# Line sweeps of a nine-tap convolution: shared pads and one run of 268 columns for each product

## What was changed

The four images of a group stand in one flat buffer at a pitch of 68 (64 elements and four zeros), so that the zeros behind one image are those ahead of the next. `hi` and `lo` are buffers of their own. Each product reads 268 columns (4 x 68 - 4) in one run and writes 268 columns of PSUM; 12 of them are between the images and are not read. There are three runs of nine products, w_lo x hi, w_hi x hi, w_hi x lo, all into the same sums, and VectorE reads them straight from PSUM, without the copy and the addition.

```diff
+    PITCH = W + PAD
+    COLS = NI * PITCH - PAD
...
-        parts = [sb(f"prop_parts{s}", [P, 2, NI, W + 2 * PAD], F32R) for s in range(NG)]
-        hi = [t[:, 0, :, :] for t in parts]
-        lo = [t[:, 1, :, :] for t in parts]
+        parts = [[sb(f"prop_{n}{s}", [P, NI * PITCH + PAD], F32R) for s in range(NG)] for n in ("hi", "lo")]
+
+        def images(flat):
+            return flat.rearrange("p (i w) -> p i w", w=PITCH)[:, :, 0:W]
+        hi, lo = ([images(t[:, PAD:PAD + NI * PITCH]) for t in part] for part in parts)
...
-        ps = [ctx.enter_context(nc.psum_tensor(f"prop_ps{s}", [P, 2, NI, W], F32)) for s in range(NG)]
-        sums = [sb("prop_sum", [P, NI, W])] * NG
+        ps = [ctx.enter_context(nc.psum_tensor(f"prop_ps{s}", [P, CH], F32)) for s in range(NG)]
+        conv = [images(t[:, 0:NI * PITCH]) for t in ps]
...
-                            for k in range(TAPS):
-                                pe.matmul(ps[s][:, 1, :, :], w_lo[:, d % 2, k * P:(k + 1) * P], hi[s][:, :, k:k + W],
-                                          start=(k == 0), stop=False, skip_group_check=True)
-                            pe.wait_ge(s_lo[s], t + H * d)
-                            for k in range(TAPS):
-                                mm = pe.matmul(ps[s][:], w_hi[:, d % 2, k * P:(k + 1) * P], parts[s][:, :, :, k:k + W],
-                                               start=False, stop=(k == TAPS - 1), skip_group_check=True)
+                            for w, part in ((w_lo, 0), (w_hi, 0), (w_hi, 1)):
+                                if part == 1:
+                                    pe.wait_ge(s_lo[s], t + H * d)
+                                for k in range(TAPS):
+                                    mm = pe.matmul(ps[s][:, 0:COLS], w[:, d % 2, k * P:(k + 1) * P],
+                                                   parts[part][s][:, k:k + COLS], start=(w is w_lo and k == 0),
+                                                   stop=(part == 1 and k == TAPS - 1))
...
-                            dve.tensor_copy(sums[s][:], ps[s][:, 1, :, :]).then_inc(s_sum[s], 1)
-                            dve.wait_ge(s_sum[s], 2 * t + (2 * LINES * d - 1))
-                            dve.tensor_tensor(sums[s][:], ps[s][:, 0, :, :], sums[s][:], ALU.add).then_inc(s_sum[s], 1)
-                            dve.wait_ge(s_sum[s], 2 * t + 2 * LINES * d)
-                            dve.scalar_tensor_tensor(line(d, s, t), sums[s][:], 0.0, line(d, s, t), ALU.max,
+                            dve.scalar_tensor_tensor(line(d, s, t), conv[s], 0.0, line(d, s, t), ALU.max,
                                                      ALU.add).then_inc(s_new[s], 1)
```

More of the change, by code:

```diff
@@ L174, in layer1 @@
         s_conv = [sem(f"p_conv{s}") for s in range(NG)]
-        s_sum = [sem(f"p_sum{s}") for s in range(NG)]
         s_new = [sem(f"p_new{s}") for s in range(NG)]
@@ L229, in _ @@
                 act.wait_ge(s_zero, 1)
-                for line_part in hi + lo:
-                    for side in (0, PAD + W):
-                        act.activation(line_part[:, :, side:side + PAD], zero[:], ACT.Copy).then_inc(s_edge, 1)
+                for t in parts[0] + parts[1]:
+                    gaps = t[:, 0:NI * PITCH].rearrange("p (i w) -> p i w", w=PITCH)[:, :, 0:PAD]
+                    act.activation(gaps, zero[:], ACT.Copy).then_inc(s_edge, 1)
+                    act.activation(t[:, NI * PITCH:NI * PITCH + PAD], zero[:, 0, :], ACT.Copy).then_inc(s_edge, 1)
                 def split(d):
@@ L242, in round_line @@
                 def round_line(d, t, s):
-                    act.activation(hi[s][:, :, PAD:PAD + W], line(d, s, t), ACT.Copy).then_inc(s_hi[s], 1)
+                    act.activation(hi[s], line(d, s, t), ACT.Copy).then_inc(s_hi[s], 1)
                 for d in range(4):
@@ L282, in rest_of_line @@
                     dve.wait_ge(s_hi[s], t + (1 + H * d))
-                    dve.tensor_tensor(lo[s][:, :, PAD:PAD + W], line(d, s, t), hi[s][:, :, PAD:PAD + W].bitcast(F32),
+                    dve.tensor_tensor(lo[s], line(d, s, t), hi[s].bitcast(F32),
                                       ALU.subtract).then_inc(s_lo[s], 1)
```

## What the kernel has to compute

```python
def _conv1d(x, w):
    return jax.lax.conv_general_dilated(x, w, window_strides=(1,), padding=((PAD, PAD),), dimension_numbers=('NCH', 'OIH', 'NCH'))

def _propagate(x, w, axis, reverse):
    xm = jnp.moveaxis(x, axis, 0)
    if reverse:
        xm = xm[::-1]
    def step(prev, cur):
        new = cur + jax.nn.relu(_conv1d(prev, w))
        return (new, new)
    _, outs = jax.lax.scan(step, xm[0], xm[1:])
    res = jnp.concatenate([xm[:1], outs], axis=0)
    ...
x = _propagate(x, w_down, 2, False)
x = _propagate(x, w_up, 2, True)
x = _propagate(x, w_right, 3, False)
x = _propagate(x, w_left, 3, True)
...
# K = 9, PAD = 4; in the program:
x = x + _L1_conv_ref(_gn(x), L1_conv_w_down, L1_conv_w_up, L1_conv_w_right, L1_conv_w_left)
```

## Where the time went without the edit

| | |
|---|---|
| time, median of 3 runs (lowest, highest) | 7667.14 us (7666.75, 7667.16) |
| the profiled execution: its own time, its span | 7653.07 us, 7651.2 us |
| products of the sweeps, first and last start (L271) | 2334.9 us, 3992.9 us |
| TensorE busy, whole span | 6347.1 us (83%) |
| VectorE, ScalarE, GpSimd busy | 5561.5, 3302.6, 4288.8 us |
| granted TensorE clock, 2500 to 3400 us | 1.00 |

### Its profile

One profiled execution on the slowest core, in us unless ns is written; L12 is line 12 of the kernel. 1 busy time (PEld: TensorE's weight loads), 2 busy tenths in 40 slices (PEclk: granted clock), 3 DMA queues, 4 the chain that ended last, 5 costly groups with the idle time before them and its releaser, 6 DMA issues. The chain is left out here.

```text
span 7651.2 us, 100763 instructions
## 1 busy us (share of the span) xinstructions
PE 6347.1 (83%) x21099; PEld 3361.7 (44%) x21099; DVE 5561.5 (73%) x12732; ACT 3302.6 (43%) x6248; POOL 4288.8 (56%) x3936
## 2 busy tenths in 40 slices
PE   4999999999997999999985877777777777776653
PEld 2444444444446888888872322322222222222221
DVE  6999999999984555566674377777767676776667
ACT  3666666666662111122211244444444444444444
POOL 3888888888870000100002277777777777777774
PEclk9999999999998999999997988899889888887655
DMA  4444444444442000000003377777777777777767
GB/s 176 154 162 168 151 150 160 150 152 158 152 152 85 0 3 0 0 0 0 0 0 123 107 211 219 210 222 206 214 209 210 214 211 208 212 220 214 207 198 278
DMA packets 412698, 1121.53 MB, mean 147 GB/s; under 512 B 60372, under 2 KB 192290, under 8 KB 370914
## 3 DMA queue, kind: packets, MB, share of 16 engines
q0 software_dynamic: 187200, 629.56, 28.3%
q1 hardware_dynamic: 225064, 488.13, 18.4%
HBM read 989.00 MB, written 128.46 MB: 146 GB/s over the span
## 5 line engine op out<-in xcount | busy, mean ns | idle before, releaser
L1187 POOL DMA_INDIRECT d_ring<-corner_table,d_idx_now x2304 | 2383.6, 1035 | 806.7 <-issue 457.7
L1507 DVE SCALAR_TENSOR_TENSOR d_mix<-d_ring,d_w_now,d_mix 128x128 f32<-128x128 f32 x6912 | 1943.9, 346 | 862.6 <-ACT d_mix L1250 830.0
L1250 ACT ACTIVATE d_mix<-d_ring,d_w_now 128x128 f32<-128x128 f32 x2304 | 909.9, 400 | 1655.0 <-DMA d_ring<-corner_table,d_idx_now 1551.3
L917 POOL TENSOR_TENSOR X<-X 128x512 f32<-128x512 f32 x1024 | 1304.4, 1288 | 395.1 <-DVE X L959 395.1
L1352 PE MATMUL d_ps_s<-small,d_mix 128*128 128x128 f32 x2304 | 622.7, 348 | 827.9 <-DVE d_mix L1507 825.2
L275 PE MATMUL prop_ps<-prop_parts,prop_w_hi 128*128 128x512 f32 x4536 | 1180.0, 405 | 0.0
L959 DVE TENSOR_TENSOR_SCAN X<-X,m_pB 128x512 f32<-128x512 f32 x896 | 1133.9, 1271 | 1.8
L830 PE MATMUL m_pY<-X,small 128*128 128x512 f32 x2048 | 1013.8, 592 | 0.0
L1352 PEld LDWEIGHTS d_ps_s<-small,d_mix 128*128 128x128 f32 x2304 | 337.4, 153 | 1467.2 <-DVE d_mix L1507 1201.7
L275 PEld LDWEIGHTS prop_ps<-prop_parts,prop_w_hi 128*128 128x128 f32 x4536 | 821.6, 189 | 188.4
L243 ACT ACTIVATE prop_parts<-X 128x256 fp32r (+1 forms) x512 | 276.5, 541 | 1382.5 <-DVE X L299 1382.0
(11 more groups left out here) (220 smaller groups left out, 7099.2 us busy)
## 6 DMA issues: line engine op xcount, KB each, us to landing
X<-c_scratch SPq DMA_DIRECT2D x256, 1024.0 KB, 4.9
corner_table<-d_tT SPq DMA_DIRECT2D x512, 128.0 KB
d_ring<-corner_table,d_idx_now POOLq DMA_INDIRECT x2304, 3.7
X<-in_x SPq DMA_DIRECT2D x8, 2048.0 KB, 23.4
m_res<-in_x SPq DMA_DIRECT2D x64, 256.0 KB, 5.1
x_scratch<-m_res SPq DMA_DIRECT2D x64, 256.0 KB, 2.0
X<-x_scratch SPq DMA_DIRECT2D x8, 2048.0 KB, 9.5
prop_x<-x_scratch SPq DMA_DIRECT2D x8, 2048.0 KB, 11.7
```

Source lines behind the costliest of these rows:

```text
L917: pool.tensor_tensor(hc[:, n % NHC, :], h[:, n, :], Cb[:, n, :], ALU.mult).then_inc(s.HC, 1)
L1187: pool.indirect_dma_start(out=ring[:, m % RING, :], out_offset=None, in_=flat, in_offset=bass.IndirectOffsetOnAxis(ap=idx_now[:, m:m + 1], ...
L1250: act.activation(R[:, k % 3, t, :], ring[:, m % RING, 0:P], ACT.Copy, scale=w_now[:, par, 4 * m:4 * m + 1]).then_inc(s_r0, 1)
L1507: dve.scalar_tensor_tensor(R[:, k % 3, t + j, :], ring[:, m % RING, corner * P:(corner + 1) * P], w_now[:, par, 4 * m + corner:4 * m + cor ...
```

## Measured

Slower: a run takes 0.66% more time than it did.

The kernel got slower: 7714.83 us (median of 8 runs, 7708.5 to 7717.47) against 7664.0 us (7658.56 to 7670.56), a ratio of 1.0066 with a 95% interval of 1.0055 to 1.0077. That is 51 us more, and outside the range of the prediction (7540 to 7690).

A forecast was written before the change was run, and what follows sets the result against it. The prediction took TensorE's products in the line sweeps as the bound: 0.15 us less a unit times 504 units, 77 us, and with the turns 80 us less. It gave 7587 us, range 7540 to 7690.

The forecast's parts named there:

- TensorE sets the pace, and VectorE's steps are worth nothing: Line sweeps: TensorE has no idle time; the two VectorE steps removed, 0.42 us each, gain nothing inside a sweep.
- The few us for the turns of the sweeps: Turns of the sweeps: removing the two VectorE steps saves perhaps 3 us in all.
- The clock: TensorE products in the sweeps: bare columns counted at 2.4 GHz, 107 ns for 256 and 213 ns for 512.
- The price of a product: TensorE in the sweeps: one run of 268 columns takes about 115 ns, a unit of 27 takes 3.11 us, not 3.26.
- a price on each run of 64 columns: Sweep products: time above the bare columns, 14 and 28 ns, is about 3.4 ns a run for both shapes.
- a price of the nine more products: Each sweep unit: nine more weight loads stay hidden as long as a load fits under 115 ns.
- The strongest way to the other side: Sweep products: surcharge per column, not per run; 268 columns cost 126 ns, unit 3.41 us, kernel 7740 us; slower had 0.20.
- A weight load that can't go faster than 121 ns: Sweep products: such a load leaves a unit at 3.27 us and the time unchanged; within 0.2% had 0.12.

## Afterwards

### Why the prediction was wrong

**TensorE sets the pace, and VectorE's steps are worth nothing: right.** The prediction said that the chain over VectorE and ScalarE hides under the other group's products. VectorE lost 427 us of busy time, and the wait for TensorE's sums ahead of its step grew from 0.76 to 1.9 us. The unit followed TensorE's products alone, in the strided sweeps too (3.36 us at 3801 us). The few us for the turns of the sweeps were right in size: TensorE's idle time in the sweeps fell by 3 us.

**The clock: no part in it.** The granted clock is 1.00 from 3000 to 3400 us in both kernels, the 2.4 GHz level.

**The price of a product: wrong, and this is the step that failed.** The prediction took the time over the bare columns (14 ns of 121 for 256 columns, 28 of 241 for 512) as a price on each run of 64 columns, 3.4 ns (its own numbers give 3.5), and so gave 115 ns to one run of 268. It put a surplus on columns, and a price of the nine more products, at nothing. Two sizes that have their runs in proportion to their columns can't tell a price of runs from one of columns. Measured: 256 columns cost 122.2 ns in four runs and 119.1 in one, and 512 cost 232.2 in one run where eight took 241. A run is thus worth 1.0 to 1.3 ns, about a third of what was assumed. The rest stays however contiguous the read is: from 256 to 512 columns in one run a column costs 0.442 ns in place of the bare 0.417, and 5.9 ns are left on each product with its one run. By these 268 columns take 124.4 ns; 124.8 was measured.

**The main cause of the 51 us** is that the change buys a cheap thing with two dear ones: 324 multiplied columns of padding a unit, and nine more products, for 81 runs. Two kernels that lie between the two take the steps one by one:

| step, per unit | unit after it | change |
|---|---|---|
| the kernel before: 18 products, 108 runs, 6912 columns | 3.26 us | |
| nine more products, with the same runs and columns | 3.30 us | +0.04 |
| one run a product in place of four (81 fewer) | 3.21 us | -0.09 |
| 268 columns in place of 256 (324 more): the changed kernel | 3.37 us | +0.16 |
| all | | +0.11 |

Over 504 units 0.11 us make 55 us, less 3 at the turns: 52, and the sweeps grew by 51.3. The times of the kernels go the same way: with the nine more products alone the ratio to the kernel before was 1.0028 (7676.52 us), with one run of 256 columns it was 0.9961 (7625.2 us; this kernel leaves part of the convolution out), and the changed kernel has 1.0066. So the 12 columns between the images are worth about 80 us in 13608 products, and without them the change would have gained some 0.4%. The step to nine more products has the shorter VectorE chain too, which did not outweigh even 4 ns a product.

What the nine more products cost is the least certain of the three. Their 0.04 us are about 4 ns each, but in the kernel before two products of 256 columns took only 1 ns more than one of 512 (2 x 121.1 against 241.1), and a product of 256 columns in four runs took 121.1 ns there and 122.2 with the changed buffers. How much is a product's own and how much is where its data stand is open.

**The rivals.** The strongest way to the other side, as it was put, was a surcharge on each column: 126 ns and 7740 us. It was nearest to what happened (124.8 ns, 7715 us), though not the whole of it, since a run does cost a little and the nine added products cost some 4 ns each. It had a chance of 0.20 behind it, which was too low for two prices that fitted the rows equally well. A weight load that can't go faster than 121 ns fell: products went at 119.1 ns with a load each, and 27-column products of a later layer, with a new load each, at 111. That a load has no price at all when it fits under the product is not shown: no run separates it from the rest of the product.

**Where the surplus sits.** With bfloat16 for parts and weights, the same 27 products of 268 columns in one run took 114.8 ns each and the kernel 7577.73 us (one run, 7672.74 before on that chip). So about 10 ns of 124.8 come with the float32r format (its kernel kept fewer bits, and was otherwise the changed one). The Trainium skill ("TensorE: Matmul & The Clock Gate", "Wait — 56ns, not 53.3ns?") gives a warm product as its columns at 2.4 GHz and about 2.5 ns; the bfloat16 product agrees (111.7 + 3.1), the float32r one (111.7 + 13.1) does not. Whether the float32r surplus arises in the stream of columns or in the load stays partly open, as the bfloat16 run changed both. A part that grows with the columns, 0.025 ns each or 7 ns of the 13 for 268, was there between 256 and 512 columns with one load each. Where the reads start is not the main part: with all nine taps reading from column 0 a product took 124.0 ns in place of 124.9. And the surplus is there at the full clock only. In the first unit of the sweeps, at a granted clock of 0.50, products started 213 ns apart with 256 columns in four runs, 427 with 512 in eight, and 223 with 268 in one: their bare columns at 1.2 GHz (213.3, 426.7, 223.3), with nothing for runs, format or product.

### What to carry to other kernels

Before trading runs for columns or products, price each by itself: here, at the full clock, a float32r column cost 0.44 to 0.48 ns, a run 1.0 to 1.3 ns, and a product that was added at the same columns and runs about 4 ns. So closing three gaps with 12 columns of multiplied padding lost (5.7 ns for 3.1), and splitting each product of 512 columns into two of 256 cost 0.04 us on a unit of 3.26. Where two shapes in a trace keep the same ratio of runs to columns, their times can't say which of the two has the price; look for a third shape, or leave the chances near even. Taking steps off an engine that already waits moved nothing here but its waiting time.

### What the runs showed of the hardware that was not expected

- With 128 columns a product the granted clock was 0.50 ahead of the sweeps and 0.50 through all of them, to 5246 us, and the kernel took 8910.36 us (one run); with 256 or 268 columns it rose to 1.00 near the start of the sweeps. The records show TensorE busy for 500 of 500 us at 0.50, so a full busy row doesn't mean a full clock. What kept the clock down is not shown.
- Products with a new load of 128 four-byte weights each had a least distance that their columns did not set: at a granted clock of 0.50, 213 ns with 27 columns and with 128 (256 columns take the same 213 by their number alone); at 1.00, 111 ns with 27 columns. If the 111 ns hold for float32r too, which no run shows, a product shorter than 256 columns could save at most 8 ns on the 119.1 of one run of 256 (an estimate from these rows).
- At 0.50 the float32r products of both kernels took their bare columns. In the kernel before they start 213 ns apart with 256 columns and 426 to 427 with 512, in the kernel after 223 ns apart with 268. These are the rows of the first unit of the sweeps before, nine products each, the second over 4.04 us where at the full clock it was 2.33:

```profile
2334.86 2.29 PE L271 MATMUL prop_ps<-prop_parts,prop_w_lo 128*128 128x256 f32 x9 [14.71 <-ACT prop_parts L243]
2336.95 4.04 PE L275 MATMUL prop_ps<-prop_parts,prop_w_hi 128*128 128x512 f32 x9
```

- The nine taps of a row don't cost the same: in the kernel before, the products of 256 columns start 116 to 129 ns apart, in the same pattern in each unit. The prices here are means of nine or more.
- A bfloat16 weight load shows 97 ns where a float32r one shows 188. The Trainium skill ("TensorE: Matmul & The Clock Gate", "Weight-path perf modes — Fast Weight Load (FWL) and DoubleRow") says that a fast load is used for 128 weights when the type isn't FP32; the two durations agree with that if float32r counts as FP32, and the loads of plain float32 in a later layer (27-column products) show 187 ns.
